# Causal attention in float32r: two parts instead of three, 32-row groups of four heads, and two sequences shifted against each other

## What was changed

The three bf16 parts become two: a float32r part and the fp32 rest, rounded to float32r. Three products (part by part, part by rest, rest by part) of 8 rows make 24 rows, so a head takes a 32-row group and four heads share the 128 rows: G goes from 8 to 4, the spreads of a chunk from 16 with three matmuls each to 8 with two. The maxima are split in two as well, and selmax and negT keep the same 32-row groups. The six banks become two rings of three: maxima in banks 0 to 2 (the first sequence's, in 0 to 5), exponentials in 3 to 5. The second sequence's maxima are interleaved with the first one's scores for the exponentials, and the second one's scores with the first six value steps. The front's first step no longer waits for all exponentials, and its square is put behind the exponential number 17 of 24. The constants are rounded to float32r once by VectorE.

```diff
     H, HD, EPS = 16, 8, 1.1920929e-07
-    G, J, W = 8, 2, 64
-    PART_K = (0, 0, 1, 0, 2, 1)
-    PART_Q = (0, 1, 0, 2, 0, 1)
-    RING = 6
+    G, J, W = 4, 4, 32
+    PART_K = (0, 0, 1)
+    PART_Q = (0, 1, 0)
+    RING = 3
...
-    FRONT_AT = {1: 0, 3: 1, 6: 2, 9: 3, 11: 4, 15: 5}
+    FRONT_AT = {1: 0, 4: 1, 6: 2, 8: 3, 11: 4, 13: 5}
+    SQUARE_AT = UNITS + 5
...
-        selk = [st.sbuf(f"selk{i}", [P, G, J, W], BF16) for i in range(3)]
-        selq = [st.sbuf(f"selq{i}", [P, G, J, W], BF16) for i in range(3)]
-        selmax = st.sbuf("selmax", [P, H, P], BF16)
+        selk = [st.sbuf(f"selk{i}", [P, G, J, W]) for i in range(2)]
+        selq = [st.sbuf(f"selq{i}", [P, G, J, W]) for i in range(2)]
+        selmax = st.sbuf("selmax", [P, G, P])
+        rounded = [st.sbuf(f"rounded{i}", [P, G, J * W]) for i in range(5)]
+        identr = st.sbuf("identr", [P, P])
...
-        kparts = [st.sbuf(f"kpart{i}", [P, C], BF16) for i in range(3)]
-        qparts = [st.sbuf(f"qpart{i}", [P, C], BF16) for i in range(3)]
-        kpad, qpad = (st.sbuf(n, [P, G, C], BF16) for n in ("kpad", "qpad"))
+        kparts = [st.sbuf(f"kpart{i}", [P, C]) for i in range(2)]
+        qparts = [st.sbuf(f"qpart{i}", [P, C]) for i in range(2)]
+        kpad, qpad = (st.sbuf(n, [P, G, C]) for n in ("kpad", "qpad"))
         vm = st.sbuf("vm", [P, TPC, QUADS, PER * STEP])
-        mx, negrest = st.sbuf("mx", [P, TPC, H]), st.sbuf("negrest", [P, TPC, H])
-        negparts = st.sbuf("negparts", [P, TPC, 3, H], BF16)
-        negT = st.sbuf("negT", [P, C], BF16)
+        mx = st.sbuf("mx", [P, TPC, H])
+        negparts = st.sbuf("negparts", [P, TPC, J, W])
+        negT = st.sbuf("negT", [P, C])
...
+        BIG = 2 * J
+        real = lambda ap: ap.bitcast(FP32R)
+        selk_r, selq_r = rounded[0:2], rounded[2:4]
+        selmax_r = rounded[4]
+        negs = negparts[:, :, :, 0:2 * G].rearrange("p t j (g a) -> p t g j a", a=2)
+
+        def unit(n):
+            return (0, n // J * 2, 2, n % J) if n < BIG else (1, 0, G, n % J)
+
+        def max_bank(n):
+            return n % (2 * RING) if n < UNITS else n % RING
+
+        def turn_bank(b):
+            return bank[RING + b * (UNITS + 1) % RING]
+
+        def exp_bank(n):
+            return bank[RING + (n + 1 + n // UNITS) % RING]
...
-                    norm_act_square(nc, act, ns, c + 1, cen[:, :], sq[:, :])
                     for j, (copy, square) in enumerate(((qc, sqq), (kc, sqk))):
                         act.wait_ge(qkr_ready, c * 3 + j + 1)
                         nc.scalar.activation(square[:, :], bank[j][:, :], ACT.Square)
                         nc.scalar.activation(copy[:, :], bank[j][:, :], ACT.Copy).then_inc(qk_copied, 1)
-                    for i, (part, rest) in enumerate(((kparts[0], ke), (qparts[0], qc), (kparts[1], ke), (qparts[1], qc))):
-                        act.wait_ge(rest_ready, c * 6 + i + 1)
-                        nc.scalar.activation(part[:, :], rest[:, :], ACT.Copy).then_inc(part_ready, 1)
+                    for i, (part, rest) in enumerate(((kparts[0], ke), (qparts[0], qc))):
+                        act.wait_ge(rest_ready, c * 4 + i + 1)
+                        nc.scalar.activation(real(part[:, :]), rest[:, :], ACT.Copy).then_inc(part_ready, 1)
...
-                            nc.scalar.activation(negT[0:3 * H, b * S:(b + 1) * S], bank[6 + b][0:3 * H, 0:S],
+                            nc.scalar.activation(real(negT[:, b * S:(b + 1) * S]), turn_bank(b)[:, 0:S],
                                                  ACT.Copy).then_inc(negT_ready, 1)
                         act.wait_ge(scoreT_ready, c * ALL + u + 1)
-                        nc.scalar.activation(probs[u // UNITS][:, u % UNITS, :], bank[u % RING][:, :],
+                        nc.scalar.activation(probs[u // UNITS][:, u % UNITS, :], exp_bank(u)[:, :],
                                              ACT.Exp).then_inc(exp_done, 1)
+                        if u == SQUARE_AT and not last:
+                            norm_act_square(nc, act, ns, c + 2, cen[:, :], sq[:, :])
...
-                    for i, (rest, part, out) in enumerate(((ke, kparts[0], ke), (qc, qparts[0], qc),
-                                                           (ke, kparts[1], kparts[2]), (qc, qparts[1], qparts[2]))):
-                        dve.wait_ge(part_ready, c * 4 + i + 1)
-                        nc.vector.tensor_tensor(out[:, :], rest[:, :], part[:, :], ALU.subtract).then_inc(rest_ready, 1)
+                    for i, (whole, part, rest) in enumerate(((ke, *kparts), (qc, *qparts))):
+                        dve.wait_ge(part_ready, c * 2 + i + 1)
+                        nc.vector.tensor_tensor(real(rest[:, :]), whole[:, :], part[:, :], ALU.subtract).then_inc(rest_ready, 1)
...
                         dve.wait_ge(max_done, c * ALL + (b + 1) * UNITS)
-                        ch.wait(ch.mark(nc.vector.tensor_scalar(negparts[:, two, 0, :], mx[:, two, :], -1.0, None, ALU.mult)))
-                        ch.wait(ch.mark(nc.vector.scalar_tensor_tensor(negrest[:, two, :], mx[:, two, :], -1.0,
-                                                                       negparts[:, two, 0, :], ALU.mult, ALU.subtract)))
-                        ch.wait(ch.mark(nc.vector.tensor_copy(negparts[:, two, 1, :], negrest[:, two, :])))
-                        nc.vector.tensor_tensor(negparts[:, two, 2, :], negrest[:, two, :], negparts[:, two, 1, :],
+                        most = mx[:, two, :].rearrange("p t (g j) -> p t g j", j=J)
+                        ch.wait(ch.mark(split_high(nc, most, negs[:, two, :, :, 0])))
+                        nc.vector.tensor_tensor(real(negs[:, two, :, :, 1]), most, negs[:, two, :, :, 0],
                                                 ALU.subtract).then_inc(neg_ready, 1)
...
                     for i in range(SPREADS):
-                        sel, parts = (selk, kparts) if i < G else (selq, qparts)
+                        sel, parts = (selk_r, kparts) if i < G else (selq_r, qparts)
                         if i % G == 0:
-                            pe.wait_ge(part_ready, c * 4 + (3 if i < G else 4))
-                            pe.wait_ge(rest_ready, c * 6 + (5 if i < G else 6))
+                            pe.wait_ge(rest_ready, c * 4 + 3 + i // G)
                         if i >= SPREAD_RING:
                             pe.wait_ge(pad_ready, c * SPREADS + i - SPREAD_RING + 1)
-                        for part in range(3):
-                            mm = nc.tensor.matmul(bank[i % SPREAD_RING][:, :],
-                                                  sel[part][:, i % G, :, :].rearrange("p j w -> p (j w)"),
-                                                  parts[part][:, :], start=part == 0, stop=part == 2)
+                        for part in range(2):
+                            mm = nc.tensor.matmul(bank[i % SPREAD_RING][:, :], real(sel[part][:, i % G, :]),
+                                                  real(parts[part][:, :]), start=part == 0, stop=part == 1)
                         mm.then_inc(pad_ps, 1)
 
                 def chunk(c, last):
 
...
+                    def scores_for_maxima(b, pair):
+                        qt, g0, gn, _ = unit(2 * pair)
+                        qt, cols = 1 - qt, S // (1 + qt)
+                        for g in range(gn):
+                            for u in (2 * pair, 2 * pair + 1):
+                                n, j = b * UNITS + u, u % J
+                                if g == 0 and n >= 2 * RING:
+                                    ahead = RING if n >= UNITS + RING else 2 * RING
+                                    pe.wait_ge(max_done, c * ALL + n - ahead + 1)
+                                rows, t0 = slice(W * j, W * j + W), b * S
+                                nc.tensor.matmul(bank[max_bank(n)][:, g * cols:(g + 1) * cols],
+                                                 real(qpad[rows, g0 + g, t0 + qt * P:t0 + qt * P + P]),
+                                                 real(kpad[rows, g0 + g, t0:t0 + cols]), start=g == 0, stop=False)
+                        for u in (2 * pair, 2 * pair + 1):
+                            own = bank[max_bank(b * UNITS + u)][:, :].rearrange("p (g c) -> p g c", g=gn)
+                            nc.tensor.matmul(own[:, :, cols - P:cols], identb[:, :], mask[:, 0:gn, :],
+                                             start=False, stop=True).then_inc(score_ready, 1)
 
                     def turn_maxima(b):
                         pe.wait_ge(neg_ready, c * SEQ + b + 1)
-                        if b == 0:
-                            pe.wait_ge(done, c + 1)
+                        if b:
+                            pe.wait_ge(exp_done, c * ALL + b * UNITS - RING + 1)
                         for t in range(2):
-                            mm = nc.tensor.matmul(bank[6 + b][0:3 * H, t * P:(t + 1) * P],
```

(119 more changed lines are left out.)

38 lines of the change are left out of this document (15 added, 23 removed).

## The computation

```python
scale = HD ** (-0.5)
xh = x.reshape(b, t, H, HD).transpose(0, 2, 1, 3)          # H = 16 heads, HD = 8
q_c_norm = _rms_norm(einsum(c_q, W_UQ), q_norm_w)
q = jnp.concatenate([q_c_norm, einsum('bhtd,rd->bhtr', q_c_norm, W_QR)], axis=-1)
k_c, v_c = (kv[..., :HD], kv[..., HD:])
k = jnp.concatenate([_rms_norm(k_c, k_norm_w), einsum('bhtd,rd->bhtr', xh, W_KR)], axis=-1)
scores = jnp.einsum('bhqd,bhkd->bhqk', q, k) * scale
attn = jax.nn.softmax(scores + causal, axis=-1)
ctx = jnp.einsum('bhqk,bhkd->bhqd', attn, v_c)
out = jnp.einsum('bhtd,od->bhto', ctx, W_O)
```

## Where the time went without the edit

| | before |
|---|---|
| median of three runs | 6214.91 us (6213.03 to 6219.99) |
| profiled execution, time / span | 6212.99 / 6211.3 us |
| mean granted clock of TensorE | 0.889 |
| stage l1a, scores of first to last chunk | 1491.9 to 2478 us |
| in the stage: granted clock, eight of nine 62 or 120 us stretches | 0.94 to 0.95, one 0.96 |
| in a stretch of 120 us (1980 to 2100): PE / DVE / ACT / POOL busy | 101.5 / 65.2 / 55.9 / 24.1 us |
| l1a_probs, exponentials, ACT L914 | x384, mean 631 ns |
| l1a_mx, maxima, DVE L979 | x384, mean 679 ns |
| spreads, PE L1062 | x752 recorded (768 made), mean 441 (k) and 379 ns (q) |
| weight loads of scores, PEld L1078 and L1107 (bf16, 64 rows) | mean 101 and 94 ns |
| rsum copies, ACT L920, four per chunk | 2.39 us |
| copies of v, ACT L898, four per chunk | 0.79 us |
| part copies of q and k, ACT L890 / subtractions, DVE L968 | mean 630 ns / 719 to 805 ns |

### One profiled run, no edit

One profiled execution on the slowest core, in us unless ns is written; L12 is line 12 of the kernel. 1 busy time (PEld: TensorE's weight loads), 2 busy tenths in 40 slices (PEclk: granted clock), 3 DMA queues, 4 the chain that ended last, 5 costly groups with the idle time before them and its releaser, 6 DMA issues. The chain is left out here.

```text
span 6211.3 us, 68697 instructions
## 1 busy us (share of the span) xinstructions
PE 5197.4 (84%) x22604; PEld 2973.5 (48%) x22652; DVE 3711.5 (60%) x6615; ACT 2451.1 (39%) x4187; POOL 1023.6 (16%) x1443
## 2 busy tenths in 40 slices
PE   7989898987888888669896977946688999997998
PEld 3545454554444444445553544523244555553554
DVE  5656565654545455431687888869944444555766
ACT  4656565613444444134352534412233443432221
POOL 2222222213221212212121211200011000000000
PEclk9989898978999999679796988957888999998999
DMA  1000000000000000000101001010000000000000
GB/s 48 1 1 1 1 1 1 1 1 4 0 0 0 0 0 0 31 2 1 32 15 29 14 20 28 10 44 18 16 10 10 0 0 0 0 0 12 0 0 27
DMA packets 88111, 58.46 MB, mean 9 GB/s; under 512 B 77936, under 2 KB 78320, under 8 KB 87024
## 3 DMA queue, kind: packets, MB, share of 16 engines
q1 hardware_dynamic: 87920, 56.15, 3.0%
HBM read 34.61 MB, written 21.50 MB: 9 GB/s over the span
## 5 line engine op out<-in xcount | busy, mean ns | idle before, releaser
L1769 PE MATMUL l1e_ps<-l1e_hg,l1f_w 128*128 128x512 f32 x1152 | 517.2, 592 | 0.0
L1698 ACT ACTIVATE l1e_hg<-l1e_ps,l1f_w 128x512 f32<-128x512 f32 x576 | 378.3, 689 | 39.8 <-PE l1e_ps L213 32.1
L1687 POOL TENSOR_TENSOR x<-x,l1e_wy 128x512 f32<-128x512 f32 x144 | 227.6, 1580 | 998.7 <-DVE l1e_wy L1732 927.7
L1769 PEld LDWEIGHTS l1e_ps<-l1e_hg,l1f_w 128*128 128x128 f32 x1152 | 218.6, 190 | 220.9 <-issue 208.8
L211 PE MATMUL l1e_ps<-l1e_n_high,l1f_w_high 128*128 128x512 f32 x576 | 253.0, 439 | 75.3 <-DVE l1e_n_rest L1716 51.6
L517 POOL TENSOR_TENSOR l0a_ga<-l0a_ga,l0a_y 128x512 f32<-128x512 f32 x128 | 169.4, 1324 | 796.8 <-ACT l0a_ga L430 661.4
L2564 PE MATMUL l3a_ps<-l3a_qe,l3a_key 128*128 128x512 f32 x512 | 264.8, 599 | 16.5 <-ACT l3a_negT L2388 16.5
L979 DVE TENSOR_REDUCE l1a_mx<-l1a_ps 128x2 f32<-128x512 f32 (+1 forms) x384 | 232.3, 679 | 74.0 <-PE l1a_ps L1083 74.0
L360 PE MATMUL l0a_ps<-l0a_y,l0a_w 128*128 128x512 f32 x512 | 240.5, 615 | 17.3 <-ACT l0a_h L426 14.4
L1732 DVE SCALAR_TENSOR_TENSOR l1e_wy<-l1e_ps,l1f_w,l1e_gs 128x512 f32<-128x512 f32 x128 | 96.0, 750 | 242.8 <-PE l1e_ps L1769 235.7
L2391 ACT ACTIVATE l3a_probs<-l3a_ps 128x512 f32<-128x512 f32 x256 | 153.0, 598 | 208.0 <-PE l3a_ps L2567 208.0
(11 more groups left out here) (524 smaller groups left out, 11728.8 us busy)
## 6 DMA issues: line engine op xcount, KB each, us to landing
x<-in_x SPq DMA_DIRECT2D x1, 4096.0 KB, 12.1
l2a_v_scratch<-l2p_v SPq DMA_DIRECT2D x16, 256.0 KB, 2.4
l2a_q_scratch<-l2p_q SPq DMA_DIRECT2D x16, 256.0 KB, 2.6
l2a_k_scratch<-l2p_k SPq DMA_DIRECT2D x16, 256.0 KB, 3.2
l2o_o<-l2a_o_scratch SPq DMA_DIRECT2D x16, 256.0 KB, 3.2
out_xt<-x SPq DMA_DIRECT2D x1, 4096.0 KB, 11.1
l0a_w<-in_l_attention SPq DMA_DIRECT2D x1, 3098.0 KB, 9.9
l2r_k<-l2a_k_scratch SPq DMA_DIRECT2D x96, 32.0 KB, 1.8
```

Source lines behind the costliest of these rows:

```text
L1687: nc.gpsimd.tensor_tensor(xs, xs, wy[:, n % 2, :], ALU.add).then_inc(summed, 1)
L1698: nc.scalar.activation(hg[:, n % 2, j, :], bank[j][:, :], ACT.Gelu_apprx_tanh, bias=b1[:, e, j:j + 1]).then_inc(hg_ready, 1)
L1769: mm = nc.tensor.matmul(bank[4 + n % 2][:, :], w2[:, e, j, :], hg[:, n % 2, j, :], start=j == 0, stop=j == FT - 1)
```

## Timing with the edit

New time over old: 1.0199, so slower.

| | before | changed |
|---|---|---|
| median of three runs | 6214.91 us | 6338.38 us (6329.61 to 6347.76) |
| ratio, 95% interval | | 1.0199 (1.0181 to 1.0217) |
| span of the profiled execution | 6211.3 us | 6327.9 us |

The change costs 2.0%: 123 us by the medians, 117 us by the spans. On the page of the changed kernel the difference lies in one stretch: slices 10 to 16 of 40 are the stage l1a, and there PEclk, the granted TensorE clock, reads 6 and 7 where it read 8 once and 9 otherwise.

The account below looks back on a forecast made before the run. A strictly serial chunk of 64.9 us, sixteen times, was taken as the bound. Gains of 9.6 less 3.0 us lost in the middle net 6.6 per chunk, 106 us in all, constants under 5: 6110 us, range 6030 to 6185.

Parts of the forecast that it names:

- The front: Norm, projection, splits and spreads around a chunk's scaling, up to its first score: predicted gain 9.6 us per chunk.
- fewer and cheaper spreads: Spreads before the first score: 16 matmuls and 8 copies replace 48 and 16; 12.6 us becomes 8.4, gain 4.2.
- one split less: Between a chunk's scaling and its first spread: the missing second split saves 1.4 us.
- earlier slots: Next chunk's front work placed earlier among the value steps: gain 0.5 us per chunk.
- the earlier mean, square and variance: Run beside the last exponentials; last exponential to next scaling falls from 6.6 to about 3.1 us, gain 3.5.
- The terms for the spreads: Spread copies with fp32 output 5.1 us, behind copies of the sums 2.4 and of v 0.8; given as 8.4.
- The middle: First score to last exponential of a chunk: from 27.8 to about 31 us, 3.0 us lost.
- this price of the middle: Pair of scores 0.9 us plus pair for the maxima 0.75, so 1.7 for both; middle about 31 us.
- some values: In the middle: exponentials at 0.50 us each overlap the second sequence's maxima and some value steps, not priced separately.
- lock step: In the middle: rings of three banks, pairs needing two, tie TensorE, ScalarE and VectorE together; within the 3.0 us loss.
- The four-byte loads: Weight loads with every small matmul: 196 ns each, against 94 to 101 before.
- The counter-case: 32-row float32r matmuls several times slower: pairs cost 2 us more, middle 38 us or more, 6250 us; chance of slower 0.09.

## Afterwards

### Why the prediction was wrong

**The front came out right, in part by luck.** The stage l1a works through 16 chunks, each about 65 us before. The prediction said that fewer and cheaper spreads, one split less and earlier slots shorten the way from a chunk's scaling (the last step of its layer norm) to its first score by 6.1 us, and the earlier mean, square and variance the way from the last exponential to the next scaling by 3.5. Measured: 6.0 (30.5 to 24.5) and 3.3 (6.6 to 3.3). These 9.3 us per chunk were really won. But inside the first of them the terms were off against each other: the way from the scaling to the first spread fell from 17.9 to 17.4 us, not by the 1.9 us that were foreseen, and the spreads took 7.1 us, not 8.4. (The terms for the spreads, 5.1, 2.4 and 0.8, also add up to 8.3.)

**The middle was wrong, and it decides the sign.** The prediction gave 31 us for the part from the first score to the last exponential, 3 us more than before, and it took 43.9, 16.1 us more. 16.1 less 9.3 is 6.8 us per chunk, times 16 about 109 us, nearly all of the 117 us between the spans.

**The failed step is this price of the middle.** It rests on 1.7 us for a round, a pair of scores for the exponentials plus a pair for the maxima, from matmuls and loads at a granted clock of 0.94 to 0.95, which the stage had before. In the changed kernel 36 of the 43.9 us of the middle run at 1.2 GHz, and the four rounds of a chunk take 2.11 to 2.87 us, 10.0 in all in place of 6.8. With 64 rows per matmul and the full clock the kind of round that took 2.87 us took 1.60, so that at full clock the price would have held. It also shows in matmuls that nobody touched: a bf16 mask matmul went from 278 to 381 ns. The rounds are 3 of the 13 us that were missing. For the others the prediction does not list what makes up its 31 us, but the trace shows where the time goes. The eight pairs for the maxima ahead of the first score for an exponential, at the prediction's 0.75 us each 6.0, took 12.3 us with VectorE busy nearly throughout, and just as long with 64 rows. And the new order puts value steps and the next front's mean and variance between the second sequence's scores, 8.2 us of TensorE's time there, and the prediction names "some values" without a price for them.

**The main cause is the half clock that the 32-row matmuls bring in this order.** With each small matmul reading 64 rows in place of 32 and nothing else changed in number, order, columns, type or banks (but another attention computed), the kernel took 6213.24 us: the whole loss of 2.0% gone. At half clock the round took 2.12 us with 64 rows and 2.11 with 32, so the rows act through the clock, which was 0.84 in the stage in place of 0.71. That run does not restore the middle: in its trace, of its fastest execution (6193.96 us), it took 38.4 us, 20.5 of them still at half clock, and it is the shorter ways ahead of it and behind it that bring the total back to that of before. The new format alone, in the old order, lost the clock too (0.74 in the stage, against 0.95), and its 6.9 us of gain per chunk ahead of the scores shrank to a total of 6203.38 us, 0.2% below before.

**The second cause is the order, which the prediction saw and sized too low.** The new order with the old bf16 format took 6264.46 us, 0.8% more than before: its middle is 35.0 us against 27.8, with the clock at 0.93. The prediction feared that rings of three banks, of which a pair takes two, run TensorE, ScalarE and VectorE in lock step. That reason is not shown. In that run ScalarE waited 164 us for scores (58.6 before), but the score matmuls waited only 7.8 us for exponentials; TensorE was late because it had value steps and the next front's matmuls, 6.0 us per chunk, to do between the scores. No run separates this from the size of the rings.

**The two together cost more than their sum.** Format alone gave -14 us and order alone +48, together +34, but the change as a whole gave +123. The other 89 us exist only where both meet. The waits of ScalarE for scores in 1520 to 2480 us go the same way: 58.6 us before, 84.2 with the format alone, 164.0 with the order alone, 253.6 with both. A reading that fits, but that no run isolates: the new order makes TensorE the engine that the exponentials wait for, so that what the clock takes from TensorE is lost in full.

**The four-byte loads are a part, not the cause of the clock.** They were charged at 196 ns and took 270 to 296, at half clock for the most part. Two-byte pads in the changed kernel gave 96 us back, while the clock of the stage stayed at 0.74; some of that gain is clock, since the middle had 31 us at half in place of 36.

**The counter-case named the right instructions and not the reason.** It was that small 32-row matmuls stream or load several times slower, at 6250 us. At the same clock they took as long as 64-row ones; they were slower by the clock, and the 128-row matmuls between them as well. The end was higher still, 6338 us. (Its middle of 38 us would by the prediction's own sum give about 6225 us, not 6250.)

**What stays open** is why the chip grants 1.2 GHz here. Idle time may explain the fall, which came behind some 6 us in which TensorE was busy about half of the time, but not that the clock stayed low: stretches with TensorE busy 2.00 of 2.00 us remained at 0.50. (Busy includes modelled latency, so gaps between small matmuls could be hidden in it.) Four row groups side by side gave 0.72, but that kernel did the same work in no less time, so it does not settle whether the amount of work on the array per microsecond counts. A full-array matmul of 512 columns behind each pair raised the clock in some chunks and lowered it in others. And 64 rows lifted the float32r kernel only to 0.84, so that the order or the stalls have a share that was not taken apart. Another computation of the scores also changes the data on the array, and no run separates that.

### What to carry to other kernels

Before you trade matmuls of many rows for more matmuls of few rows, price the result at both clock levels: here the lower one stayed for 34 us with TensorE busy, and it slowed every TensorE instruction around. Read the granted clock of short stretches beside the busy time, and compare an instruction that the change did not touch. When you move matmuls between those that feed another engine, add up what TensorE has to do per unit of that engine: here a pair of scores (0.87 us) kept ahead of its exponentials (1.0 us), and a pair with a value step (1.67 us at full clock) did not.

### What was not expected of the hardware

- TensorE's clock stayed at 1.2 GHz for 34 us with the engine shown busy nearly throughout, and came back (0.95 at 2028 to 2030 us) only after the fp32 value matmuls and the mean on all 128 rows had set in.
- Rows per matmul changed the mean clock of the stage from 0.71 (32 rows) to 0.84 (64 rows) with float32r. With bf16 score weights in the same order it was 0.74 (32 rows) and 0.93 (64 rows), but those two kernels differ in their spreads and selmax matmuls too.
- Full-array filler, one 512-column matmul behind each of 16 pairs of a chunk, left the mean clock of the stage at 0.71, while that of single middles spread to 0.53, 0.61 and 0.70.
- A round of small float32r matmuls takes the same time with 32 rows as with 64 at the same clock (2.11 and 2.12 us). The Trainium skill, page "TensorE: Matmul & The Clock Gate", section "LDWEIGHTS (loading the stationary operand)", says that a load's time hangs on its columns and not on its rows; this agrees: four loads in a row took 0.50 us with 32 rows and with 64, at half clock.
